# The sort stage of a routed attention block: the product of block marks and token names moves from ScalarE to VectorE

## Chip, core and metric

One core of a Trainium2 chip runs the whole kernel. The metric is the device time of one execution in microseconds (us). The engines are named as the profile names them: PE is TensorE, PEld its weight loads, ACT is ScalarE, DVE is VectorE, POOL is GpSimd and SP is the engine that only issues DMAs and waits.

## What is computed

An attention layer over 32 sequences of 256 tokens with 128 features, a residual and a layer norm; then a layer in which each of the 8192 tokens goes to two of eight experts, again with a residual and a layer norm. Cut to what matters here:

```python
scores = softmax(x @ gate_w.T)                  # x: 8192 tokens of 128 features, 8 experts
top_scores, sel = top_k(scores, 2)              # two experts for each token
order = argsort(sel.T.reshape(-1), stable=True) # tokens grouped by expert
y = grouped_swiglu(x[order % N], counts, w1, w2, w3)
out = zeros.at[order % N].add(y * scores_sorted[:, None])
```

## The kernel before

The kernel has three stages. **Attention** works through the 32 sequences and ends with each token's row (128 features and its eight expert weights) in DRAM and with a bf16 mark for each token of which of the 28 pairs of experts it has chosen. **The sort** turns these marks into a list: sorted by pair, position q of the list gets the name (the row number) of a token. **The main loop** gathers 64 blocks of 128 tokens in that order by indirect DMA, and runs 155 items, each one expert over one block, before the results are scattered back.

The sort has 64 tiles of 128 tokens, one token on each partition, and each token knows its place in the list: `place_blk` is the block and `place_row` the row in the block. DVE works in eight sets of eight tiles (`SETS` and `SET`, loop at L1082). For a set it writes two one-hot tensors: `blkhot` (L1084, 64 blocks by 8 tiles, fp16) marks the block, and `rowhot` (L1089, 128 rows by 8 tiles, fp16) marks the row. ACT then makes `blkval` (L608): for each tile, the tile's column of `blkhot` times `low_f`, a number on each partition that holds the low part of the token's name (1 to 2048). That is one ACT instruction of 64 elements for each tile. PE adds up, for each tile, `rowhot` (weights) times `blkval` (moving) in `list_ps` (L758), which so gets each name at its row and block. The low part starts again after 16 tiles, and each 16 tiles have a column group of their own in `list_ps`; `high_f` adds the high part later.

The four tensors have four buffers each. `set_done` counts PE's finished sets; DVE waits at L1083 before it writes a buffer again, and ACT waits for `blkhot_ready` (L605) and `set_done` (L606). Behind its eight sets DVE makes a count of the pairs that each block holds (`under` L1106 to `scan` L1112), waits for `set_done` of all sets (L1114), and names the tokens of the first eight blocks (`name_tokens`, L1095 to L1103). `token_ready` from there releases POOL's gathers (L476). DVE goes on with the list of items (`count_past`, `list_items`) and with the other 56 blocks' names. PE's first items need a gathered block, turned by PE (L772) and copied by ACT (L615), the weights that ACT copies into `w_now` (L625), and the table of items. ACT loads its Silu table (L601) just before the sort.

`low_f` is made by DVE at L959 before the attention loop, from integers that POOL writes.

Of the kernel before, what the change touches and what calls it, by code (L numbers as in the profile page):

```python
# [7 lines left out]
F16 = mybir.dt.float16  # L8
# [3 lines left out]
ALU = mybir.AluOpType  # L12
ACT = mybir.ActivationFunctionType
X = mybir.AxisListType.X

P = 128
# [3 lines left out]
def wait(engine, semaphore, value):  # L20

    if value > 0:
        engine.wait_ge(semaphore, value)
# [33 lines left out]
def attention_moe(nc, x, w_qkv, gate_w, w1, w2, w3, out):  # L57
    BATCHES, N, D = x.shape
    E, _, H = w1.shape
    C = N // P  # L60
    TILES = BATCHES * C
# [8 lines left out]
    BLOCKS = TOKENS // P  # L70
# [11 lines left out]
    SET = 8  # L82
    SETS = TILES // SET
    LOW = 16
# [29 lines left out]
    with ExitStack() as ctx:  # L114
        def sb(name, shape, dt=F32):
            return ctx.enter_context(nc.sbuf_tensor(name, shape, dt))

        def sem(name):
            return ctx.enter_context(nc.semaphore(name))
# [17 lines left out]
        count_i = sb("count_i", [P, P, SET], I32)  # L137
        count16 = sb("count16", [P, P, SET], I16)
        low_i = sb("low_i", [P, HIGHS, LOW], I32)
        low_f = sb("low_f", [P, TILES])  # L140
        high_i = sb("high_i", [P, HIGHS, BLOCKS], I32)
        high_f = sb("high_f", [P, HIGHS, BLOCKS])
        edge_i = sb("edge_i", [P, 1], I32)
# [62 lines left out]
        place_row = sb("place_row", [P, TILES], I16)  # L206
        blkhot = sb("blkhot", [P, 4, BLOCKS, SET], F16)
        rowhot = sb("rowhot", [P, 4, P, SET], F16)
        blkval = sb("blkval", [P, 4, SET, BLOCKS], F16)
        named = sb("named", [P, HIGHS, BLOCKS])  # L210
        named_one = sb("named_one", [P, HIGHS, BLOCKS])
        token = sb("token", [P, BLOCKS], U32)
# [38 lines left out]
        list_ps = bank[3][:, 0:HIGHS * BLOCKS].rearrange("p (h n) -> p h n", h=HIGHS)  # L251
# [58 lines left out]
        blkhot_ready = sem("blkhot_ready")  # L310
        rowhot_ready = sem("rowhot_ready")
        blkval_ready = sem("blkval_ready")
        set_done = sem("set_done")
# [211 lines left out]
        def _(act):  # L525
# [74 lines left out]

            act.preload_act_table(ACT.Silu)  # L601

            for j in range(SETS):

                act.wait_ge(blkhot_ready, j + 1)  # L605
                wait(act, set_done, j - 3)  # L606
                for t in range(SET):
                    ins = act.activation(blkval[:, j % 4, t, :], blkhot[:, j % 4, :, t], ACT.Copy,  # L608
                                         scale=low_f[:, j * SET + t:j * SET + t + 1])
                ins.then_inc(blkval_ready, 1)  # L610

            def keep_block(n):

                act.wait_ge(turned, n + 1)
                act.activation(xT_all[:, n, :], blkT_ps[n % 2][:, 0:P], ACT.Copy).then_inc(xT_placed, 1)  # L615
# [34 lines left out]
        def _(pe):  # L650
# [102 lines left out]
            for j in range(SETS):  # L753
                pe.wait_ge(rowhot_ready, j + 1)
                pe.wait_ge(blkval_ready, j + 1)
                for t in range(SET):
                    low = (j * SET + t) % LOW
                    ins = pe.matmul(list_ps[:, j * SET // LOW, :], rowhot[:, j % 4, :, t], blkval[:, j % 4, t, :],  # L758
                                    start=(low == 0), stop=(low == LOW - 1))
                ins.then_inc(set_done, 1)  # L760
            pe.wait_ge(scan_ready, 1)
# [51 lines left out]
        def _(ve):  # L813
# [105 lines left out]
            def shifts(g):  # L919

                ve.wait_ge(rstd_ready, g.n + 1)
                ve.scalar_tensor_tensor(out=g.of(shift), in0=g.of(mv)[:, :, 0], scalar=-1.0, in1=g.of(rstd),  # L922
                                        op0=ALU.mult, op1=ALU.mult).then_inc(shift_ready, 1)

            def pick(g):

                ve.wait_ge(rank_ready, g.n + 1)
                ve.tensor_tensor(g.of(picked), rank_ps[:, 0:g.tiles, :], pairhot[:, g.tile:g.tile + g.tiles, :],
                                 ALU.mult)\
                    .then_inc(picked_ready, 1)  # L930

            def place_rows(g):

                ve.wait_ge(picked_ready, g.n + 1)
                ve.tensor_reduce(rank_all[:, g.tile:g.tile + g.tiles], g.of(picked), X, ALU.add).then_inc(ranked, 1)

            def sum_scores(g):

                ve.wait_ge(expd_ready, g.n + 1)
                ve.tensor_reduce(g.of(total), g.of(expd), X, ALU.add).then_inc(total_ready, 1)  # L940

            def invert_sum(g):

                ve.wait_ge(total_ready, g.n + 1)
                ve.reciprocal(g.of(rtotal), g.of(total)).then_inc(rtotal_ready, 1)
# [10 lines left out]
            ve.tensor_copy(code_f[:], code_i[:])  # L956
            row_max(1)
            ve.tensor_copy(count16[:], count_i[:])
            ve.tensor_copy(low_f[:], low_i[:].rearrange("p h l -> p (h l)"))  # L959
            ve.tensor_copy(high_f[:], high_i[:])  # L960
            ve.tensor_copy(edge_f[:, 0:1], edge_i[:])
            ve.tensor_scalar(edge_f[:, 1:2], edge_i[:], float(P), None, ALU.add)
# [41 lines left out]
            def tabled(ins):  # L1004

                made_steps[0] += 1
                ins.then_inc(table, 1)
                ve.wait_ge(table, made_steps[0])
# [56 lines left out]
            with nc.allow_low_precision(reason="whole numbers up to TOKENS"):  # L1065
                tabled(ve.tensor_tensor(start16[:], upto[:], count_ps, ALU.subtract))
                tabled(ve.tensor_tensor(started[:], pairhot[:], start16[:, None, :].broadcast_to([P, TILES, PAIRS]),
                                        ALU.mult))
                pick(two)
                tabled(ve.tensor_tensor(half16[:], started[:, :, 0:PAIRS // 2], started[:, :, PAIRS // 2:PAIRS],  # L1070
                                        ALU.add))
                place_rows(two)
                tabled(ve.tensor_tensor(quarter16[:], half16[:, :, 0:PAIRS // 4], half16[:, :, PAIRS // 4:PAIRS // 2],
                                        ALU.add))
                shifts(two)
                tabled(ve.tensor_reduce(started_f[:], quarter16[:], X, ALU.add))
                ve.wait_ge(ranked, G)
                tabled(ve.tensor_tensor(place[:], started_f[:], rank_all[:], ALU.add))
                ve.tensor_scalar(place_blk[:], place[:], P.bit_length() - 1, None, ALU.logical_shift_right)
                tabled(ve.tensor_scalar(place_row[:], place[:], P - 1, None, ALU.bitwise_and))  # L1080
                sum_scores(two)
                for j in range(SETS):  # L1082
                    wait(ve, set_done, j - 3)  # L1083
                    ve.tensor_tensor(blkhot[:, j % 4], count16[:, 0:BLOCKS, :],  # L1084
                                     place_blk[:, None, j * SET:(j + 1) * SET].broadcast_to([P, BLOCKS, SET]),
                                     ALU.is_equal).then_inc(blkhot_ready, 1)
                    if j == 0:
                        invert_sum(two)
                    ve.tensor_tensor(rowhot[:, j % 4], count16[:],  # L1089
                                     place_row[:, None, j * SET:(j + 1) * SET].broadcast_to([P, P, SET]),  # L1090
                                     ALU.is_equal).then_inc(rowhot_ready, 1)

            def name_tokens(part, lo, hi):

                ve.tensor_tensor(named[:, :, lo:hi], list_ps[:, :, lo:hi], high_f[:, :, lo:hi], ALU.add)\  # L1095
                    .then_inc(named_ready, 1)
                ve.wait_ge(named_ready, part + 1)
                ve.scalar_tensor_tensor(out=named_one[:, :, lo:hi], in0=list_ps[:, :, lo:hi], scalar=0.0,
                                        in1=named[:, :, lo:hi], op0=ALU.is_gt, op1=ALU.mult)\
                    .then_inc(named_one_ready, 1)  # L1100
                ve.wait_ge(named_one_ready, part + 1)
                with nc.allow_low_precision(reason="whole numbers below TOKENS"):
                    ve.tensor_reduce(token[:, lo:hi], named_one[:, :, lo:hi].rearrange("p h n -> p n h"), X, ALU.add)\  # L1103
                        .then_inc(token_ready, 1)
# [130 lines left out]
```

## Time and profile before

| | |
|---|---|
| time, median of 3 runs | 403.5 us (403.23 to 403.86) |
| the profiled execution, device time | 404.86 us |
| its span, first to last instruction | 403.0 us |
| attention | about 0 to 135 us |
| sort, from `place` to the first names | about 140 to 162 us |
| first gathers, first items' tables | about 162 to 171 us |
| main loop on PE | about 171 to 388 us |
| last results out | to 403 us |

PE is busy for 86% of the span, DVE for 69%, ACT for 70% and POOL for 50%. Every instruction has a start and a duration in the trace. On one engine the next instruction can start before the last one's recorded end, so the distance from start to start is what an instruction costs its engine in a row of such instructions. The chain of work that ended last is followed backwards from the last instruction; a wait is put down to the engine that came last.

### The profile page before, as it was taken

What the parts mean: (1) busy time and instruction counts of PE and PEld (TensorE: products, weight loads), DVE (VectorE), ACT (ScalarE), POOL (GpSimd) and SP (SyncE); (2) the same over time, 40 slices, a digit from 0 to 9 for tenths busy, and PEclk for the clock granted to TensorE, in tenths of its full rate; (3) what the DMA queues carried; (4) which work ended last, traced back from release to release, by engine and by line L of the source; (5) the groups of instructions that cost most, each with busy time, mean ns of one, the idle gap of its engine ahead of it and who ended that gap; (6) DMA issues with size and microseconds to landing.
All of it is one profiled execution on the core that took longest, in us unless ns stands there. A gap on an engine that the chain in (4) does not pass through costs nothing.

```text
span 403.0 us, 9898 instructions
## 1 busy us (share of the span) xinstructions
PE 346.7 (86%) x2847; PEld 332.0 (82%) x2847; DVE 278.1 (69%) x1235; ACT 280.2 (70%) x749; POOL 200.1 (50%) x345
## 2 busy tenths in 40 slices
PE   6999999999998023299999999999999999999950
PEld 4888888888887012199999999999999999999950
DVE  2688888888889962734555667776677766777660
ACT  3687887887886499267777777777777777767610
POOL 4023223223223500677772766667666777555682
PEclk9999999999999655579999999999999999999985
DMA  7813123123101100122220111111111111000100
GB/s 213 227 38 95 56 68 95 56 68 96 55 28 58 43 14 0 35 58 57 58 55 23 36 38 37 43 42 34 34 38 37 42 35 35 32 21 28 35 33 13
DMA packets 25891, 21.28 MB, mean 53 GB/s; under 512 B 2920, under 2 KB 23792, under 8 KB 25840
## 3 DMA queue, kind: packets, MB, share of 16 engines
q1 hardware_dynamic: 21744, 12.00, 10.2%
q0 software_dynamic: 4096, 8.66, 8.0%
q8 instruction: 25, 0.41, 0.4%
q14 instruction: 26, 0.21, 0.2%
HBM read 12.00 MB, written 8.65 MB: 51 GB/s over the span
## 4 chain that ended last, share of the span: by engine, by line
PE 68%; DVE 11%; ACT 11%; POOL 3%; issue 3%; DMA 2%; DVEq 0%; SPq 0%; POOLq 0%
PE bank L779 33%; PE bank L788 16%; PE bank L679 5%; ACT blkval L608 5%; PE bank L700 4%; ACT prob L550 3%; DVE hid L842 3%; PE bank L671 2%; PE bank L665 2%; DVE nmax L828 2%; PE bank L689 2%; PE bank L772 2%; DVE stats L851 2%; POOL out_dram L496 2%; DMA rows_all<-rows,token 1%
## 5 line engine op out<-in xcount | busy, mean ns | idle before, releaser
L779 PE MATMUL bank<-xT_all,w_now 128*128 x1240 | 166.1, 278 | 1.0 <-ACT xT_all L615 0.9
L779 PEld LDWEIGHTS bank<-xT_all,w_now 128*128 128x128 f32 x1240 | 153.2, 195 | 1.5 <-issue 1.5
L625 ACT ACTIVATE w_now<-w 128x512 f32 x155 | 96.4, 624 | 10.6 <-issue 7.0
L620 ACT ACTIVATE act<-bank 128x256 f32<-128x256 f32 x155 | 59.5, 384 | 57.7 <-PE bank L779 56.9
L1151 DVE TENSOR_TENSOR gated<-act,bank 128x256 f32<-128x256 f32 x155 | 64.6, 417 | 44.0 <-ACT act L620 41.9
L788 PE MATMUL bank<-w2s,gated 128*128 x620 | 94.5, 275 | 0.1
L476 POOL DMA_INDIRECT rows_all<-rows,token x64 | 62.4, 975 | 39.8 <-DVE token L1103 21.5
L788 PEld LDWEIGHTS bank<-w2s,gated 128*128 128x128 f32 x620 | 81.5, 192 | 0.3 <-issue 0.3
L496 POOL DMA_INDIRECT out_dram<-rows_all,token x64 | 63.9, 999 | 17.3 <-issue 11.3
L1159 DVE SCALAR_TENSOR_TENSOR rows_all<-bank,rows_all 128x128 f32 x155 | 53.8, 347 | 26.5 <-issue 25.5
L679 PE MATMUL bank<-xT,y 128*128 128x256 f32 x128 | 36.2, 407 | 4.5 <-ACT y L538 4.5
L700 PE MATMUL bank<-v,probT 128*128 128x137 f32 x256 | 35.5, 281 | 0.9 <-ACT probT L556 0.9
L700 PEld LDWEIGHTS bank<-v,probT 128*128 128x128 f32 x256 | 32.2, 190 | 1.3 <-ACT probT L556 1.3
L556 ACT ACTIVATE probT<-bank 128x512 f32<-128x512 f32 x32 | 19.0, 594 | 17.4 <-PE bank L689 17.4
L679 PEld LDWEIGHTS bank<-xT,y 128*128 128x128 f32 x128 | 22.2, 193 | 9.7 <-ACT y L538 7.9
L568 ACT ACTIVATE rows_all<-hid,shift,rstd 128x128 f32<-128x128 f32 x64 | 26.4, 494 | 5.2 <-DVE shift L922 5.2
L550 ACT ACTIVATE prob<-bank,nmax 128x256 f32<-128x256 f32 x64 | 26.8, 472 | 1.2
L828 DVE TENSOR_REDUCE nmax<-bank 128x2 f32<-128x512 f32 x32 | 21.9, 683 | 8.1 <-PE bank L679 7.1
L489 POOL TENSOR_TENSOR rstd<-var,minus_half 128x2 f32<-128x2 f32 (+1 forms) x35 | 24.1, 688 | 4.8
L1170 DVE TENSOR_SCALAR rows_all<-rows_all,mv,rstd 128x128 f32<-128x128 f32 x64 | 22.4, 351 | 3.3 <-POOL rstd L489 3.3
L486 POOL TENSOR_TENSOR var<-mv,eps_col 128x2 f32<-128x2 f32 (+1 forms) x35 | 6.7, 193 | 35.0 <-issue 26.6
L671 PEld LDWEIGHTS bank<-wv,xT 128*128 128x128 f32 x128 | 20.8, 198 | 2.2 <-ACT xin L544 0.4
(143 smaller groups left out, 470.8 us busy)
## 6 DMA issues: line engine op xcount, KB each, us to landing
xin<-in_L_attn_x_dram SPq DMA_DIRECT2D x32, 128.0 KB, 2.2
rows<-rows_all SPq DMA_DIRECT2D x15, 272.0 KB, 2.7
w<-in_L_ffn_w_dram SPq DMA_DIRECT2D x2, 1024.0 KB, 8.2
w2s<-in_L_ffn_w_dram SPq DMA_DIRECT2D x2, 512.0 KB, 7.5
rows_all<-rows,token POOLq DMA_INDIRECT x64
out_dram<-rows_all,token POOLq DMA_INDIRECT x64
rows<-rows_all SPq DMA_DIRECT2D x2, 136.0 KB, 1.9
w_in<-in_L_attn_W_qkv_dram SPq DMA_DIRECT2D x1, 192.0 KB
```

The source lines that it names most:

```text
L476: pool.indirect_dma_start(out=rows_all[:, n, :], out_offset=None, in_=rows_dram, in_offset=bass.IndirectOffsetOnAxis(ap=token[:, n:n + 1], ...
L496: pool.indirect_dma_start(out=out_rows, in_=rows_all[:, f, 0:D], in_offset=None, out_offset=bass.IndirectOffsetOnAxis(ap=token[:, f:f + 1] ...
L550: act.activation(prob[:, b % 2, c, :], s_ps[:, c, :], ACT.Exp, bias=nmax[:, b % 2, c:c + 1]).then_inc(prob_ready, 1)
L620: act.activation(act1[:, item % 2], h_ps[item % 2][:, 0:HC * P], ACT.Silu).then_inc(act_ready, 1)
L625: act.activation(w_now[:, item % 4], w13_flat[:, bass.ds(expert, WE)], ACT.Copy).then_inc(w_placed, 1)
L679: ins = pe.matmul(s_ps[:, c, :], y[:, b % 2, c * P:(c + 1) * P], xT[:, b % 2, :], start=True, stop=True)
L700: ins = pe.matmul(o_ps[b % 2][:, c, :], probT[:, b % 2, m, c * P:(c + 1) * P], v[:, b % 4, m, :], start=(m == 0), stop=(m == C - 1))
L779: ins = pe.matmul(h_ps[item % 2][:, c * P:(c + 1) * P], w_now[:, item % 4, c * P:(c + 1) * P], xT_flat[:, bass.ds(column, P)], start=True, ...
L788: ins = pe.matmul(y_ps[item % 4][:, 0:D], gated[:, item % 4, c * P:(c + 1) * P], w2_flat[:, c * D:][:, bass.ds(expert, D)], start=(c == 0) ...
L828: ve.tensor_reduce(nmax[:, b % 2, :], s_ps, X, ALU.max, negate=True).then_inc(nmax_ready, 1)
L1151: ve.tensor_tensor(gated[:, item % 4], act1[:, item % 2], h_ps[item % 2][:, HC * P:2 * HC * P], ALU.mult).then_inc(gated_ready, 1)
L1159: ve.scalar_tensor_tensor(out=rows, in0=y_ps[item % 4][:, 0:D], scalar=rows_flat[:, bass.ds(score, 1)], in1=rows, op0=ALU.mult, op1=ALU.ad ...
```

## The change

The product of marks and names is made by DVE, one instruction for each set of eight tiles instead of one ACT instruction for each tile. The names' low parts are kept as fp16 (`low16`) instead of fp32; whole numbers up to 2048 are exact in fp16. `blkval` gets the layout of `blkhot`, blocks first and tiles innermost, so PE reads a tile's 64 values at steps of eight elements (16 bytes) where they were next to each other. ACT's loop goes. DVE waits for `blkhot_ready` before the product and counts `blkval_ready` up behind it.

```diff
-        low_f = sb("low_f", [P, TILES])
+        low16 = sb("low16", [P, TILES], F16)
-        blkval = sb("blkval", [P, 4, SET, BLOCKS], F16)
+        blkval = sb("blkval", [P, 4, BLOCKS, SET], F16)
...
-            for j in range(SETS):
-
-                act.wait_ge(blkhot_ready, j + 1)
-                wait(act, set_done, j - 3)
-                for t in range(SET):
-                    ins = act.activation(blkval[:, j % 4, t, :], blkhot[:, j % 4, :, t], ACT.Copy,
-                                         scale=low_f[:, j * SET + t:j * SET + t + 1])
-                ins.then_inc(blkval_ready, 1)
...
-                    ins = pe.matmul(list_ps[:, j * SET // LOW, :], rowhot[:, j % 4, :, t], blkval[:, j % 4, t, :],
+                    ins = pe.matmul(list_ps[:, j * SET // LOW, :], rowhot[:, j % 4, :, t], blkval[:, j % 4, :, t],
...
-            ve.tensor_copy(low_f[:], low_i[:].rearrange("p h l -> p (h l)"))
+            ve.tensor_copy(low16[:], low_i[:].rearrange("p h l -> p (h l)"))
...
+                    ve.wait_ge(blkhot_ready, j + 1)
+                    ve.tensor_tensor(blkval[:, j % 4], blkhot[:, j % 4],
+                                     low16[:, None, j * SET:(j + 1) * SET].broadcast_to([P, BLOCKS, SET]),
+                                     ALU.mult).then_inc(blkval_ready, 1)
```

## Rows read from the trace of the kernel before

**Rows 1.** The page: shares of the span, by line, in the chain that ended last.
```profile
PE bank L779 33%; PE bank L788 16%; PE bank L679 5%; ACT blkval L608 5%; PE bank L700 4%; ACT prob L550 3%; DVE hid L842 3%; PE bank L671 2%; PE bank L665 2%; DVE nmax L828 2%; PE bank L689 2%; PE bank L772 2%; DVE stats L851 2%; POOL out_dram L496 2%; DMA rows_all<-rows,token 1%
```

**Rows 2.** The chain in order of time through the sort: start us, us, what.
```profile
141.27 6.11 ACT blkval L608 x21
...
160.57 0.70 PE bank L758 x8
...
161.29 0.20 DVE named L1095
```

**Rows 3.** Waits, 134 to 172 us: who for whom, us, times, longest.
```profile
PE bank L758 <- ACT blkval L608: 19.8, 8, 7.9
...
DVE named L1095 <- PE bank L758: 7.1, 1, 7.1
```

**Rows 4.** DVE's instructions in order of time: start us, us, instruction [idle before].
```profile
134.68 0.15 DVE L895 TENSOR_TENSOR code<-bits 128x2 f32<-128x2 uint32 x1
134.75 0.21 DVE L935 TENSOR_REDUCE rank_all<-picked 128x2 f32<-128x56 f32 x1
...
140.25 0.42 DVE L1084 TENSOR_TENSOR blkhot<-count,place_blk 128x512 f16<-128x512 int16 x1
...
141.25 0.44 DVE L1084 TENSOR_TENSOR blkhot<-count,place_blk 128x512 f16<-128x512 int16 x1
...
142.21 0.41 DVE L1084 TENSOR_TENSOR blkhot<-count,place_blk 128x512 f16<-128x512 int16 x1
142.54 0.68 DVE L1089 TENSOR_TENSOR rowhot<-count,place_row 128x1024 f16<-128x1024 int16 x1
143.15 0.41 DVE L1084 TENSOR_TENSOR blkhot<-count,place_blk 128x512 f16<-128x512 int16 x1
...
152.70 0.23 DVE L1106 TENSOR_SCALAR under<-start,edge_f 64x28 f32<-64x28 f32 x1
...
154.07 0.17 DVE L1112 TENSOR_TENSOR_SCAN scan<-active,zeros 64x8 bf16<-64x8 f32 x1
```

**Rows 5.** Groups of instructions by shape, 134 to 172 us: busy us, mean ns.
```profile
L608 ACT ACTIVATE blkval<-blkhot,low_f 128x64 f16<-128x64 f16 x64 | 19.2, 392 | 0.0
...
L1089 DVE TENSOR_TENSOR rowhot<-count,place_row 128x1024 f16<-128x1024 int16 x8 | 5.5, 682 | 0.0
L758 PE MATMUL bank<-blkval,rowhot 128*128 128x64 f16 x64 | 5.5, 248 | 19.8 <-ACT blkval L608 19.8
L758 PEld LDWEIGHTS bank<-blkval,rowhot 128*128 128x128 f16 x64 | 4.6, 168 | 20.7 <-DVE rowhot L1089 15.2 <-issue 5.4
L1084 DVE TENSOR_TENSOR blkhot<-count,place_blk 128x512 f16<-128x512 int16 x8 | 3.4, 422 | 4.5 <-PE bank L758 4.5
...
L1122 DVE TENSOR_TENSOR past<-cells,item_f 64x1120 f32<-64x1120 f32 x1 | 1.3, 1317 | 0.0
...
L1109 DVE TENSOR_TENSOR among<-has_f,inside 64x224 f32<-64x224 f32 x1 | 0.4, 383 | 0.0
...
L751 PEld LDWEIGHTS bank<-seen,ones 128*128 128x128 bf16 x1 | 0.1, 105 | 2.9 <-DVE seen L916 2.9
```

**Rows 6.** Busy time by stretch: us, PE, PEld, DVE, ACT, POOL, PEclk, DMA share, GB/s.
```profile
135.00:140.00 5.00, 0.38 (x4) 0.25 (x4) 4.54 (x19) 2.00 (x6) 3.23 (x7) 0.50 0.28 85
...
170.64:175.82 5.18, 5.18 (x25) 5.18 (x26) 0.84 (x2) 2.08 (x5) 3.96 (x5) 0.51 0.24 57
175.82:181.00 5.18, 5.18 (x49) 5.18 (x48) 2.36 (x7) 3.62 (x9) 3.96 (x5) 1.00 0.29 65
```

**Rows 7.** Other engines in order of time: SP's last store, PE's first set and first item.
```profile
141.48 0.36 SPq L368 DMA_DIRECT2D rows<-rows_all  x1
...
143.90 0.68 PE L758 MATMUL bank<-blkval,rowhot 128*128 128x64 f16 x8 [7.93 <-ACT blkval L608]
...
170.64 2.07 PE L779 MATMUL bank<-xT_all,w_now 128*128 x8 [0.86 <-ACT xT_all L615]
```

**Rows 8.** The page's DMA issues: the last stores, KB each, us to landing.
```profile
rows<-rows_all SPq DMA_DIRECT2D x2, 136.0 KB, 1.9
```

## The prediction, made before the change was run

> **What bounds the kernel now.** I read the page's chain by line first [rows 1]. Most of it is PE's main loop (lines 779 and 788), which the change doesn't touch. But ACT's line 608, the product in question, stands in the chain with 5% of a span of 403.0 us. An instruction can only give back what the chain holds of it, so I read next the chain in order of time [rows 2]: ACT starts on line 608 at 141.27 and works without a break until its last product is done at about 160.44 (its 64 instructions are busy for 19.2 us, with no idle time before them [rows 5]), PE adds up the last set from 160.57, and DVE starts the names at 161.29. The reader is to see that no other engine appears in these 20 us. The waits say the same from the other side [rows 3]: PE waited 19.8 us for ACT's products, and DVE 7.1 us for PE's last set. So the sort runs at ACT's pace: 64 instructions at about 0.30 us, 2.4 us for a set, for 512 elements that DVE writes in a 0.42 us instruction when it makes blkhot [rows 5].
>
> **What follows the sort.** The names release POOL's gathers; the first items on PE start at 170.64 behind a gathered block and ACT's copy of it [rows 7]. Everything from 161.29 on hangs on the names or on DVE instructions queued behind them, so an earlier start of the names should move all of it as a block. The other thing that the gathers wait for is the last store of rows, which SP issues at 141.48 [rows 7]; such a store lands after 1.9 us [rows 8], so before 144. It isn't next in line.
>
> **Part 1: ACT's 64 instructions go.** 19.2 us of ACT time, all on the path. Behind them on ACT's queue is only the wait for the item table, which DVE writes after the names; ACT reaches that wait earlier and nobody gains by it. No DMA is moved.
>
> **Part 2: DVE gets eight products.** I price the product by blkhot's row: same 512 elements, two-byte inputs and output, one input repeated across the blocks in the same way. Start to start blkhot takes 0.33 us (142.21 to 142.54) and rowhot 0.61 (142.54 to 143.15), and a whole set 0.94 to 0.96 (141.25, 142.21, 143.15) [rows 4]. I take 0.34 for the product. The other end: a product that runs at the pace of four-byte inputs. Between 224 and 1120 elements the fp32 rows grow by (1317 - 383)/896 = 1.04 ns an element, the two-byte rows between 512 and 1024 by (682 - 422)/512 = 0.51 ns [rows 5]; 512 elements at 1.04 ns cost 0.27 us more, so 0.61. Below 0.33 no row supports a price: no two-byte DVE row here grows by less than 0.51 ns. I take the low end since dtype widths, shape and repeat are blkhot's; multiply instead of compare is the only difference.
>
> Sum of the DVE queue: the first set took 1.00 us (140.25 to 141.25, one small reciprocal among it), now 1.34. Seven sets at 0.95 + 0.34 = 1.29 give 9.03. DVE is through its sets at 140.25 + 1.34 + 9.03 = 150.62, if it never waits.
>
> **Part 3: what was hidden and is no longer.** under to scan, the five instructions between the sets and the names, ran from 152.70 inside the 7.1 us that DVE waited for PE [rows 3, 4]. That cover goes: they now stand ahead of the names. From the start of under to the start of scan is 1.37 us; the next instruction can start about 0.1 us after scan's start. So the names start at 150.62 + 1.37 + 0.1 = 152.1.
>
> **Part 4: PE.** The last product is written at about 150.7 (0.42 after its start). PE's last set took from 160.44 to 161.29, that is 0.85, from product to names; so PE is done at 151.55, 0.55 us before DVE asks. PE's set of 0.68 us [rows 7] fits in DVE's 1.29, so the wait for free buffers (line 1083) is met each time and DVE doesn't stall.
>
> The unknown is PE's read of blkval at steps of 16 bytes. The spacing of its matmuls is now (0.68 - 0.248)/7 = 62 ns. Nearest row: the weights rowhot, already read at that step, load in 168 ns, where weights that lie next to each other took 105 at the same granted clock of 0.50 [rows 5, 6], 1.6 times as long. At 1.6 times the spacing is 99 ns and a set 0.94 us: still under 1.29, nothing lost. PE keeps up until 1.29/8 = 161 ns, 2.6 times today's spacing. A gain is excluded: values next to each other are today's case. I take nothing, by the weights' row.
>
> The Trainium skill speaks against this layout: Advanced Engine Details and Errata, section SBUF Cachelines, says that SBUF is read in lines of 16 bytes and that a read which goes to another line each time pays a penalty; the new step puts every value in a line of its own. The weights' 168 against 105 ns agrees in kind; how much the moving side pays no row of this trace shows, and the page gives no figure. By that rule the sum stays as it is up to 2.6 times.
>
> **Part 5: waits and set-up.** DVE's added wait for blkhot_ready has the rest of DVE's queue behind it, and PE waits for that. blkhot is written 0.42 after its start, the product's turn comes at 0.94, so the wait is met. A met wait costs nothing that the rows show: line 935 waits for a result written just before and starts 0.07 us after its predecessor [rows 4]. At up to 0.05 each, two in a set, it would be 0.8 us in all; I take 0. The copy to fp16 instead of fp32 at line 959 is the same small instruction in the set-up: nothing.
>
> **The clock.** From the stretch 135 to 140 us, in which PE is busy for 0.38 of 5 us, until 175.8 PE's granted clock is 0.50, the 1.2 GHz level. It comes back to 2.4 GHz 5.18 us into the dense items: 25 matmuls in those 5.18 us against 49 in the next [rows 6]. The sort will keep PE busier (0.68 of 1.29 us), but 10 us with little for PE still follow before the items, as now. I take the same 5.18 us. If the clock were back at once, the 25 matmuls would take 2.6 us: 2.5 us gained. If it took twice as long: 2.5 us lost.
>
> **Sum.** Names at 152.1 instead of 161.29: 9.2 us. The profiled execution took 404.86 us with a span of 403.0, 1.86 outside it; after the change span 393.8, device time 395.7. It lies 1.36 above the median of 403.5 of the runs shown, so I take the saving off the median: 403.5 - 9.2 = 394.3.
>
> **Rivals.**
> (a) The product goes at the four-byte pace: 8 x 0.27 = 2.1 us more on DVE, 396.4. Against it: the multiply differs from blkhot's compare in the operation alone.
> (b) PE becomes the bound by the 16-byte steps. Past 161 ns the end of the sort is PE's: it starts near 141.8 and needs 64 spacings. At four times (248 ns) that is 157.7, names then: 399.9. The point from which the kernel is slower than before is (161.27 - 141.8)/64 = 304 ns, 4.9 times today's spacing; at six times (372 ns) the names come at 165.6: 407.8. This is the rival on the other side. For it: weights at that step already load slowly. Against it: 1.6 times is what they show.
> (c) The clock comes back later (up to 396.8) or earlier (down to 391.8).
> (d) The change doesn't do what it says: the sort gets faster but the loop's start doesn't follow, since something else releases it. Against it: the trace has nothing pending after 143 us but names and their followers. Time 403.5.
>
> **Chances.** Forecast 394.3, with met waits priced between 0 and 0.8 and the clock within 1 us: 0.74. (a) 0.08. (b) 0.06, of which 0.03 faster than before, 0.01 the same and 0.02 slower. (c) 0.06 later, 0.03 earlier. (d) 0.03, of which 0.02 the same and 0.01 slower. The range takes in the forecast and (a), with 1.5 us below for the clock and part of (c) above: 392.8 to 397.0. A measurement of this kernel tells about 0.2% from no change. Faster 0.94, same 0.03, slower 0.03.
>
> **What would show it.** In the profile after: blkval as eight DVE instructions near 0.42 us each (near 0.69 in (a)); DVE without idle time from 140.25 to the names; no wait of blkhot for PE; PE's eight matmuls of a set within 0.68 to 1.1 us; named at about 152.1, the first line 779 at 161.4. A named later than 153 with DVE idle before it would say (b); an early named with the loop starting late says (d). The prediction is wrong altogether if the main loop's length, from its first item to the end, changes by more than 2 us.

## The result

| | before | changed |
|---|---|---|
| time, median (lowest to highest) | 403.53 us (403.23 to 403.86) | 394.84 us (394.24 to 395.52) |
| profiled execution, device time | 404.86 us | 395.52 us |
| its span | 403.0 us | 393.4 us |
| first blkhot to the names | 21.04 us (140.25 to 161.29) | 11.72 us (140.41 to 152.13) |
| the names to the first item on PE | 9.35 us | 9.04 us |
| first item to the end of the span | 232.4 us | 232.2 us |

The ratio is 0.9768, with a 95% interval of 0.9749 to 0.9788, and stands for 9.4 us; the medians lie 8.7 us apart, a ratio of 0.9785, inside that interval. 394.3 was forecast, 392.8 to 397.0 as the range. Between the two profiled executions the difference is 9.3 us of device time. Nearly all of it lies in one row of the table: the sort is 9.3 us shorter, and what follows moved forward as a block.

The page's chain by line, for the changed kernel; line numbers behind the removed ACT loop are smaller by nine (L779 is now L770), and DVE's product is L1084:

```profile
PE bank L770 34%; PE bank L779 16%; PE bank L670 5%; PE bank L691 4%; ACT prob L550 3%; DVE hid L833 3%; PE bank L662 3%; PE bank L656 2%; DVE nmax L819 2%; PE bank L680 2%; PE bank L763 2%; DVE stats L842 2%; POOL out_dram L496 2%; DMA rows_all<-rows,token 1%; DVE best L860 1%
```

ACT's blkval, 5% of the chain in [rows 1], is gone from it, and no single line has taken its place. The chain in order of time (start us, us, what) shows the end of the sort; it answers to [rows 2]:

```profile
149.14 0.34 DVE blkval L1084
149.48 0.33 DVE blkhot L1075
149.81 0.60 DVE rowhot L1080
150.41 0.34 DVE blkval L1084
150.75 0.15 DVE under L1101
...
152.04 0.17 DVE scan L1107
152.20 0.10 DVE named L1090
...
161.17 2.07 PE bank L770 x8
```

It is one engine's queue from end to end: blkhot, rowhot, product, and then the five instructions that used to run while DVE waited. The groups of instructions by shape, 134 to 165 us of the changed kernel (busy us, mean ns, idle before), answer to [rows 5]:

```profile
L749 PE MATMUL bank<-blkval,rowhot 128*128 128x64 f16 x64 | 9.1, 299 | 6.8 <-DVE blkval L1084 6.0
L749 PEld LDWEIGHTS bank<-blkval,rowhot 128*128 128x128 f16 x64 | 7.2, 148 | 8.6 <-DVE rowhot L1080 6.3 <-issue 2.2
L1080 DVE TENSOR_TENSOR rowhot<-count,place_row 128x1024 f16<-128x1024 int16 x8 | 5.4, 680 | 0.0
...
L1084 DVE TENSOR_TENSOR blkval<-blkhot,low 128x512 f16<-128x512 f16 x8 | 3.3, 417 | 0.0
L1075 DVE TENSOR_TENSOR blkhot<-count,place_blk 128x512 f16<-128x512 int16 x8 | 3.3, 414 | 0.0
```

DVE's three groups have no idle time before them, where blkhot had 4.5 us; the eight products cost 417 ns each, as blkhot does. The other thing to see is PE: the same 64 matmuls are busy for 9.1 us instead of 5.5. In order of time, the end of the last set (start us, us, [idle before]):

```profile
150.34 0.42 DVE L1084 TENSOR_TENSOR blkval<-blkhot,low 128x512 f16<-128x512 f16 x1
...
150.90 1.13 PE L749 MATMUL bank<-blkval,rowhot 128*128 128x64 f16 x8 [0.16 <-DVE blkval L1084]
...
152.13 0.17 DVE L1090 TENSOR_TENSOR named<-bank,high_f 128x32 f32<-128x32 f32 x1
```

Eight matmuls take 1.13 us, 119 ns from one to the next ((1.13 - 0.299)/7), against 62 before [rows 7]. PE ended its last set at 152.03, 0.1 us before DVE asked for it. The change came that close to a new wait.

The chain before held one thing more than the products. ACT's load of the Silu table stood right in front of them (start us, us, what):

```profile
139.97 1.28 ACT L601
```

The first blkhot was written at 140.67 (140.25 and 0.42), and ACT's first product started at 141.27, when the load was done. So up to 0.6 us of what the change gives back was a wait for that load. In the changed kernel it runs from 140.13 beside DVE's sets, and nothing waits for it.

### The profile page after: what moved, and what is told of

It reads as the page before. It is cut to its first block, busy times and chain, and to the rows that moved or that the text cites. A ratio compares the mean times of both kernels' runs of the same rounds, so it can differ in the third digit from the quotient of the medians.

```text
span 393.4 us, 9838 instructions
## 1 busy us (share of the span) xinstructions
PE 350.3 (89%) x2847; PEld 334.5 (85%) x2847; DVE 280.0 (71%) x1243; ACT 260.6 (66%) x685; POOL 199.8 (51%) x345
## 4 chain that ended last, share of the span: by engine, by line
PE 69%; DVE 15%; ACT 6%; POOL 3%; issue 3%; DMA 2%; DVEq 0%; SPq 0%; POOLq 0%
PE bank L770 34%; PE bank L779 16%; PE bank L670 5%; PE bank L691 4%; ACT prob L550 3%; DVE hid L833 3%; PE bank L662 3%; PE bank L656 2%; DVE nmax L819 2%; PE bank L680 2%; PE bank L763 2%; DVE stats L842 2%; POOL out_dram L496 2%; DMA rows_all<-rows,token 1%; DVE best L860 1%
## 5 line engine op out<-in xcount | busy, mean ns | idle before, releaser
L770 PE MATMUL bank<-xT_all,w_now 128*128 x1240 | 166.0, 278 | 1.0 <-ACT xT_all L606 0.8
L770 PEld LDWEIGHTS bank<-xT_all,w_now 128*128 128x128 f32 x1240 | 153.0, 194 | 1.5 <-issue 1.5
L779 PE MATMUL bank<-w2s,gated 128*128 x620 | 94.5, 275 | 0.1
L779 PEld LDWEIGHTS bank<-w2s,gated 128*128 128x128 f32 x620 | 81.5, 192 | 0.3 <-issue 0.3
```

Source lines behind the costliest of these rows:

```text
L770: ins = pe.matmul(h_ps[item % 2][:, c * P:(c + 1) * P], w_now[:, item % 4, c * P:(c + 1) * P], xT_flat[:, bass.ds(column, P)], start=True, ...
L779: ins = pe.matmul(y_ps[item % 4][:, 0:D], gated[:, item % 4, c * P:(c + 1) * P], w2_flat[:, c * D:][:, bass.ds(expert, D)], start=(c == 0) ...
```

## The experiments

The theory: DVE's queue, and nothing else, now sets the start of the names, and what the names gain the kernel gains. Its rivals: PE with its steps of 16 bytes is the bound already; the layout is without effect; the end follows something else than the names. All ratios are against the kernel before on the same chip.

### The product twice

```diff
+                    ve.tensor_tensor(spare[:], blkhot[:, j % 4], low16[...], ALU.mult)
                     ve.tensor_tensor(blkval[:, j % 4], blkhot[:, j % 4], low16[...], ALU.mult)
```

> The changed kernel, with each set's product made twice on DVE, the first time into a spare tile that nobody reads. If DVE's queue paces the sort, each set grows by the product's 0.33 us from 1.27 to about 1.61 us, the names start 8 x 0.335 = 2.7 us later (about 154.8) and the kernel takes 2.7 us more than the changed one: about 397.5. If PE's matmuls on blkval at 16-byte steps (1.13 us a set) already end the sort, DVE's extra work is partly hidden behind them and the time grows by under 1 us: 395 to 396.

397.09 us, ratio 0.9829 (0.9799 to 0.9859); the changed kernel has 0.9768. DVE's first blkhot and the names in order of time:

```profile
139.34 0.42 DVE L1076 TENSOR_TENSOR blkhot<-count,place_blk 128x512 f16<-128x512 int16 x1
...
153.72 0.17 DVE L1094 TENSOR_TENSOR named<-bank,high_f 128x32 f32<-128x32 f32 x1
```

The names start 14.38 us after the first blkhot instead of 11.72: 2.66 us for eight products. The time followed with 0.6%, 2.5 us. DVE's queue is the bound, and PE's longer sets fitted behind it.

### Names in fp32

```diff
-        low16 = sb("low16", [P, TILES], F16)
+        low_f = sb("low_f", [P, TILES])
...
-                                     low16[:, None, j * SET:(j + 1) * SET].broadcast_to([P, BLOCKS, SET]),
+                                     low_f[:, None, j * SET:(j + 1) * SET].broadcast_to([P, BLOCKS, SET]),
```

> The changed kernel, with the low parts of the names kept as fp32 as before the change, so that one of the product's two inputs has four bytes. This prices the prediction's rival of a product at the four-byte pace. If the width of the inputs sets DVE's pace, the product takes 0.61 us start to start (about 0.68 long) instead of 0.33, the names come 2.2 us later and the kernel takes about 397.0. If it doesn't, the time stays at 394.8.

397.14 us, ratio 0.9830 (0.9801 to 0.9859), as expected. The product by shape, in this kernel:

```profile
L1084 DVE TENSOR_TENSOR blkval<-blkhot,low_f 128x512 f16<-128x512 f16 x8 | 5.5, 686 | 0.0
```

686 ns instead of 417, as the prediction's rival (a) had it: one four-byte input is enough for the four-byte pace. The names come 13.86 us after the first blkhot, so the fp16 names are worth 2.1 us of the sort's 9.3.

### The old layout, written by DVE

```diff
-        blkval = sb("blkval", [P, 4, BLOCKS, SET], F16)
+        blkval = sb("blkval", [P, 4, SET, BLOCKS], F16)
...
-                    ins = pe.matmul(list_ps[:, j * SET // LOW, :], rowhot[:, j % 4, :, t], blkval[:, j % 4, :, t],
+                    ins = pe.matmul(list_ps[:, j * SET // LOW, :], rowhot[:, j % 4, :, t], blkval[:, j % 4, t, :],
...
-                    ve.tensor_tensor(blkval[:, j % 4], blkhot[:, j % 4],
+                    ve.tensor_tensor(blkval[:, j % 4].rearrange("p t n -> p n t"), blkhot[:, j % 4],
```

> The changed kernel, with blkval laid out tile after tile as before the change: DVE writes the product at steps of 128 bytes, PE reads each tile's 64 values next to each other. If the 16-byte steps are what stretched PE's set from 0.68 to 1.13 us, it goes back to 0.68. The kernel's time then says what DVE pays for writing at steps: nothing (product 0.33 us start to start) and the time stays at 394.8, since PE's longer set was hidden behind the instructions under to scan; or the four-byte pace (0.61 us), and the names come 2.2 us later: 397.0.

410.46 us, ratio 1.0146 (1.0114 to 1.0179): 1.5% slower than the kernel before, and none of the times expected. DVE in order of time, and then PE's group by shape:

```profile
141.04 2.44 DVE L1084 TENSOR_TENSOR blkval<-blkhot,low 128x512 f16<-128x512 f16 x1
143.11 0.62 DVE L1075 TENSOR_TENSOR blkhot<-count,place_blk 128x512 f16<-128x512 int16 x1
143.65 0.67 DVE L1080 TENSOR_TENSOR rowhot<-count,place_row 128x1024 f16<-128x1024 int16 x1
144.25 2.42 DVE L1084 TENSOR_TENSOR blkval<-blkhot,low 128x512 f16<-128x512 f16 x1
```
```profile
L749 PE MATMUL bank<-blkval,rowhot 128*128 128x64 f16 x64 | 5.5, 248 | 25.4 <-DVE blkval L1084 25.4
```

The half about PE came out: values next to each other bring the 64 matmuls back to 5.5 us. The half about DVE did not: the same product, written at steps of 128 bytes, takes 2.43 us instead of 0.42, and the blkhot behind it 0.62. A set is 3.2 us long (141.04 to 144.25), more than ACT's 2.4. Written in this way, the old layout would have turned the change into a loss: where the product's values lie, and in which order DVE goes through them, is part of what the change costs. The next run keeps the old layout and goes through it in the other order.

### The old layout, read at steps

```diff
-                    ve.tensor_tensor(blkval[:, j % 4].rearrange("p t n -> p n t"), blkhot[:, j % 4],
+                    ve.tensor_tensor(blkval[:, j % 4], blkhot[:, j % 4].rearrange("p n t -> p t n"),
-                                     low16[:, None, j * SET:(j + 1) * SET].broadcast_to([P, BLOCKS, SET]),
+                                     low16[:, j * SET:(j + 1) * SET, None].broadcast_to([P, SET, BLOCKS]),
```

The lines taken out are those of the run above.

> The changed kernel, with blkval laid out tile after tile, and DVE going through the product in that order: it reads blkhot at steps of 16 bytes and writes the product next to each other. Beside the run in which DVE wrote at steps of 128 bytes (2.43 us a product, 410.5) it tells writing at steps from the other layout as such. If writing is what is dear, the product costs 0.61 us start to start (the pace of the fp32 names) or somewhat more, PE's set is 0.68, and the kernel takes about 397.1. If DVE's reads at steps are as dear as its writes, the product is 2.4 us again and the time about 410.

400.75 us, ratio 0.9926 (0.9902 to 0.9951): between the two times expected.

```profile
140.99 1.04 DVE L1084 TENSOR_TENSOR blkval<-blkhot,low 128x512 f16<-128x512 f16 x1
141.95 0.42 DVE L1075 TENSOR_TENSOR blkhot<-count,place_blk 128x512 f16<-128x512 int16 x1
```

A product that reads at steps of 16 bytes and writes in a row costs 0.96 us start to start, 0.62 more than the changed kernel's, and the names come 16.66 us after the first blkhot, 4.9 later. The two profiled executions differ by as much, 400.38 against 395.52 us. By the ratios it is 6.4 us; they come from different chips, each with an interval of about 1 us either way, and the changed kernel's profiled run is the slowest of its four. The product is dearer than the four-byte pace (0.61) and much cheaper than the writes of the run above. The run doesn't settle why. The two differ in the length of the step as well (16 and 128 bytes), and a DVE write at 16 bytes wasn't tried. And the names are read in another way: here each one is repeated for 64 elements in a row, where the changed kernel and the run above go through eight of them side by side. So the 1.04 us belong to the two together, the reads of blkhot at steps and the repeated name, and no run parts them.

### The layout alone, with ACT's products

```diff
-                    ins = act.activation(blkval[:, j % 4, t, :], blkhot[:, j % 4, :, t], ACT.Copy,
+                    ins = act.activation(blkval[:, j % 4, :, t], blkhot[:, j % 4, :, t], ACT.Copy,
-                                    rowhot[:, j % 4, :, t], blkval[:, j % 4, t, :],
+                                    rowhot[:, j % 4, :, t], blkval[:, j % 4, :, t],
```

> The kernel before, with blkval laid out as the change has it: ACT still makes the product tile by tile, but writes it at steps of 16 bytes, and PE reads it at those steps. This is the layout part of the change alone. If the steps are what stretched PE's set from 0.68 to 1.13 us, that shows here too; at ACT's pace of 2.4 us a set all but the last set's 0.45 us is hidden: 403.5 + 0.45 = 404.0, same within 0.2%. If ACT pays for writing at steps as DVE did at 128 bytes, its 0.30 us for a tile grows: each 0.1 us is 6.4 us more.

405.20 us, ratio 1.0021 (1.0006 to 1.0036), a little more than expected.

```profile
L608 ACT ACTIVATE blkval<-blkhot,low_f 128x64 f16<-128x64 f16 x64 | 19.5, 582 | 0.0
L758 PE MATMUL bank<-blkval,rowhot 128*128 128x64 f16 x64 | 9.1, 300 | 17.0 <-ACT blkval L608 17.0
```

PE's 9.1 us are those of the changed kernel, so the steps in its reads make them, whoever writes the tile. Almost all of it hides behind ACT: the names come 21.87 us after the first blkhot, 0.83 later, of which PE's last set explains 0.46 (1.14 us instead of 0.68) and ACT the other 0.37: from the start of its first product to the end of its last it takes 19.5 us instead of 19.2. That is all that ACT's writes at 16 bytes cost in 64 of them.

### The names ahead of the count

The five instructions under to scan go behind `name_tokens(0, 0, FIRST_BLOCKS)`.

> The changed kernel, with the five instructions under to scan moved behind the names of the first eight blocks. They stand for 1.46 us on DVE ahead of the names. If DVE alone is the bound, the names start up to 1.4 us earlier and the kernel takes about 393.4. If PE's last set, now 1.13 us long because of the 16-byte steps, ends just ahead of the names (152.03 against 152.13 in the changed kernel), DVE only swaps work for a wait: names at 152.05, the item table 1.5 us later, and the time stays within 0.5 us of 394.8.

394.68 us, ratio 0.9760 (0.9728 to 0.9793): no difference from the changed kernel. The waits (who for whom, us, times, longest) say why:

```profile
DVE named L1090 <- PE bank L749: 1.3, 1, 1.3
```

The 1.4 us that the move frees on DVE turn into 1.3 us of waiting for PE's last set; the names come 11.66 us after the first blkhot instead of 11.72. The first item starts 20.37 us after it instead of 20.76, which the time doesn't show. PE with its 16-byte steps is the next bound, just behind DVE.

### Two sets back to ACT

ACT makes the products of sets 3 and 7 in the old layout, into a tile of its own; DVE marks their blocks early.

> The changed kernel, with the products of sets 3 and 7 given back to ACT, in the old layout and a tile of their own; DVE marks the blocks of these two sets early (ahead of set 0 and of set 5) so that ACT's 2.4 us for each are done in time. DVE is rid of two products of 0.33 us. If DVE's queue sets the start of the names, they come 0.67 us earlier, and the kernel takes about 394.1. If PE or ACT ends later than DVE, the names wait for PE and the time stays at 394.8 or grows.

394.79 us, ratio 0.9757 (0.9729 to 0.9784), where the changed kernel beside it had 0.9783 (0.9759 to 0.9807). The names come 11.06 us after the first blkhot, 0.66 earlier, as expected; the time's 0.9 us is in keeping with that, but the intervals overlap and don't show it. PE's last set and the names:

```profile
150.22 0.66 PE L760 MATMUL bank<-blkact,rowhot 128*128 128x64 f16 x8
...
151.08 0.17 DVE L1121 TENSOR_TENSOR named<-bank,high_f 128x32 f32<-128x32 f32 x1
```

The old layout has a share in this. Set 7 is one of ACT's two, so PE reads it next to each other, in 0.66 us instead of 1.13. With the steps it would have ended at about 151.35 (an estimate: 150.22 and 1.13), and the names would have waited for PE.

### The clock at the first items

The changed kernel once more gave 395.66 us, ratio 0.9783, and a profile whose span is 1.0 us shorter than the first one's.

> The changed kernel itself once more, beside the three that follow and on the same chip, so that their small differences have something to stand against. Expected: 394.8 (394.2 to 395.6), with the names at about 152.1 and the first item on PE about 9.0 us later. The time from the first item to the return of PE's granted clock to 1.00 (4.6 us in the first profile, 5.2 before the change) may differ; if that is what spreads the times of one kernel over 1.3 us, the profile with the shorter stretch has the shorter span.

Busy time by stretch (us, PE, PEld, DVE, ACT, POOL, PEclk, DMA share, GB/s), first the changed kernel's first profile, then this one:

```profile
161.17:165.50 4.33, 4.33 (x20) 4.33 (x21) 0.42 (x1) 1.32 (x4) 3.42 (x4) 0.50 0.24 64
165.50:166.00 0.50, 0.50 (x5) 0.50 (x4) 0.39 (x1) 0.50 (x3) 0.20 (x2) 0.72 0.21 49
166.00:168.00 2.00, 2.00 (x20) 2.00 (x19) 0.71 (x3) 1.27 (x5) 1.70 (x2) 1.00 0.28 70
```
```profile
160.90:163.50 2.60, 2.60 (x12) 2.60 (x13) 0.01 (x1) 0.39 (x1) 1.99 (x3) 0.50 0.24 54
163.50:164.00 0.50, 0.50 (x5) 0.50 (x5) 0.41 (x1) 0.41 (x1) 0.50 (x1) 0.75 0.58 139
164.00:166.00 2.00, 2.00 (x20) 2.00 (x19) 0.61 (x2) 1.78 (x6) 1.39 (x3) 1.00 0.20 47
```

The first items begin at 161.17 and 160.90, at the 1.2 GHz level in both, and the 2.4 GHz level comes back 4.6 and 2.9 us later (a stretch at 0.72 is at the higher level for 0.44 of its time). From the first item to the end it is 232.2 and 231.5 us: 1.7 us less at the lower level, 0.7 us less to the end. The other 0.3 us of the span lie ahead of the first item. A longer stretch at the lower level goes with a longer way to the end in the other runs too: 5.3 us at the lower level and 232.6 to the end with the product read at steps, 3.2 and 231.7 with the product made twice. In the next run PE is kept at work before the items:

```diff
+            def fill(n):
+                for _ in range(n):
+                    pe.matmul(bank[0][:, 0:P], ident[:], w_in[:, 0, :], start=True, stop=True)
```

> The changed kernel, with 23 matmuls whose result nobody reads put where PE waits between the sort and the items: 14 ahead of its wait for the second part of the item table, 6 between the first two blocks, 3 behind them. It prices the granted clock at the start of the items. The theory (the level follows what PE did just before) gives a clock back at 1.00 when the items start or soon after, and up to 2.3 us less: 392.5 to 394. If only the items themselves bring it back, the return stays 4 to 5 us behind the first item and the time at 394.8, or slightly above where the added matmuls stand in the way of the blocks.

393.30 us, ratio 0.9715 (0.9692 to 0.9739). By stretch, and then PE in order of time (the item table's second part, the first item):

```profile
158.00:159.00 1.00, 1.00 (x8) 1.00 (x8) 0.61 (x2) 0.00 (x0) 0.69 (x2) 0.61 0.26 52
159.00:160.00 1.00, 1.00 (x10) 0.81 (x9) 0.40 (x2) 0.17 (x1) 0.69 (x2) 1.00 0.06 17
```
```profile
159.31 0.22 PE L765 MATMUL bank<-npast,ones 64*1 64x140 bf16 x1
...
161.75 1.06 PE L778 MATMUL bank<-xT_all,w_now 128*128 x8
```

The clock is back at 1.00 before the first item, and from there to the end it takes 230.6 us instead of 231.5 to 232.2. The first item itself is 0.6 us late in this profile: the 14 added matmuls stood in PE's queue ahead of the second item table, which came 1.9 us later behind the names than in the changed kernel. A smaller fill, with two sets on ACT as above:

> The changed kernel with two of the variants together: ACT makes the products of sets 3 and 7 (names 0.67 us earlier), and matmuls whose result nobody reads fill PE's waits between the sort and the items, now 8, 5 and 2 of them instead of 14, 6 and 3, since the 14 held up PE's second item table by some 2 us and the first item by 0.6. If the two add up, the names start 11.05 us after the first blkhot, the first item 9.1 us behind them at a granted clock of 1.00, and the kernel takes 0.7 + 2.3 + up to 0.6 us less than the changed one: about 391.8 to 392.6 beside 395.2. If the smaller fill no longer brings the clock back before the items, about 394.5.

392.76 us, ratio 0.9726 (0.9696 to 0.9755). Names 11.05 us after the first blkhot, first item 9.05 behind them, 230.45 us to the end. The two ratios, from different chips, didn't show the gain of one over the other, so both ran once more side by side:

> The changed kernel with PE's waits before the items filled by 14, 6 and 3 matmuls, as in the run e6, now beside the one that also gives two sets to ACT. Against the kernel before it should show the same ratio as then (0.9715, 0.9692 to 0.9739).

> The changed kernel with sets 3 and 7 on ACT and the smaller fill of 8, 5 and 2 matmuls, as in the run e9, on the same chip as the larger fill alone. By the profiles its names come 0.67 us earlier and its first item another 0.7 us earlier after the names (9.05 against 9.74 us), with the granted clock at 1.00 in both: 1.2 to 1.4 us less than the larger fill alone. If the two take the same time, the earlier start is lost again behind the first items.

393.56 us (0.9752, 0.9727 to 0.9777) and 392.69 us (0.9721, 0.9699 to 0.9744). The version with both is the fastest here, 10.8 to 11.2 us below the kernel before, and twice gave nearly the same; its lead over the larger fill alone is 0.9 us on this chip, less than the 1.2 to 1.4 expected, and the intervals overlap. The profile of the larger fill says where the rest went (by stretch, then its first item):

```profile
155.50:156.00 0.50, 0.50 (x5) 0.50 (x4) 0.50 (x1) 0.50 (x2) 0.49 (x1) 0.64 0.00 0
```
```profile
160.31 1.15 PE L778 MATMUL bank<-xT_all,w_now 128*128 x8 [0.23 <-issue]
```

This time its clock came back at 155.9, 3.2 us behind the first added matmul instead of 5.3, so that the fill ran through sooner, and the first item came 9.15 us behind the names instead of 9.74. What a fill of 14 costs the first item, 0.6 or 0.1 us, went with the moment of the return. The version with both, PE before and in the first item:

```profile
152.70:158.00 5.30, 5.16 (x23) 4.74 (x24) 5.02 (x14) 2.47 (x5) 4.38 (x4) 0.50 0.15 37
158.00:159.00 1.00, 1.00 (x9) 0.96 (x8) 0.96 (x6) 0.00 (x0) 0.69 (x2) 0.79 0.14 31
160.13:162.00 1.87, 1.87 (x16) 1.87 (x17) 0.19 (x1) 0.47 (x2) 1.56 (x2) 1.00 0.31 75
```

## Why the prediction was right

- **What bounded the kernel.** ACT's 64 products on the chain, no other engine in these 20 us: right. The saving came from where the chain showed it, and the stage behind it (first item to end, 232.4 and 232.2 us) didn't change. The up to 0.6 us behind ACT's table load are in the sum without being named, since it starts at DVE's first blkhot.
- **DVE's eight products.** 0.34 us each, priced by blkhot: measured 0.33 to 0.34 in the chain, and 2.66 us for eight more of them. The end of the range, 0.61, was the right price for a four-byte input, as the run with fp32 names shows.
- **The uncovered instructions.** Names at 152.1 forecast, 152.13 measured, the first item at 161.4 against 161.17. A part of that agreement is luck: the profiled run's first blkhot started 0.16 us later than before, and counted from there the names took 11.72 us, where the forecast has 11.85. Without the 1.5 us of under to scan in the sum it would have said 150.6; in the run that moves them away PE's last set stands there instead.
- **PE's reads: the term that was mis-sized.** The prediction took 99 ns at most from the weights' 168 against 105 ns, and a set of 0.94; it is 119 ns and 1.13 us. That is also outside the 0.68 to 1.1 us that the prediction named as its own sign. The row was a poor witness. The 64 weight loads of 168 ns fill only 4.6 us, so they overlap, where the load of 105 stood by itself; and with their layout unchanged they went from 168 to 148 ns, so their 168 wasn't a price of the step. PE was to be done 0.55 us before DVE asks; it was 0.1. Nor was the margin as wide as the prediction had it. 161 ns is where PE falls behind from set to set, but by its own sum the last set already holds up the names from about 141 ns on (0.55 us over seven spacings, 79 ns each, on top of 62). The measured 119 stayed under that, and so the time held. The Trainium skill's rule (Advanced Engine Details and Errata, section SBUF Cachelines: a read that goes to another 16-byte line each time pays) agrees with what was measured: 62 to 119 ns by the steps alone, in the changed kernel and with ACT's products alike. No run has a step between 2 and 16 bytes, so it isn't shown that it is the line that counts.
- **A bound set too low.** For the product the prediction took the four-byte pace, 0.61 us, as the worst end. It holds for this layout. In the old layout the same product cost 0.96 or 2.1 us start to start, and the latter is the slower kernel that the prediction had looked for on PE's side.
- **The clock.** Taken as unchanged, 5.2 us, with 2.5 us of time either way. It came back 4.6 and 2.9 us after the first item in two profiles of the changed kernel, so the first lay near the forecast and the second didn't; no run shows that the change had a part in it. A clock that is back at once was priced at 2.5 us; the fills show 1.6 to 1.9 (230.5 us from the first item to the end against 232.2 and 232.4).
- **Median and profile.** 9.2 us taken off the median gave 394.3; the median fell by 8.7, the profiled time by 9.3, and the ratio stands for 9.4. The changed kernel's four runs lie in two pairs, 394.2 and 395.5, with a mean granted clock of 0.948 to 0.949 in the lower pair and 0.942 to 0.945 in the upper. The half microsecond that is missing in the median is no larger than this spread, and the clocks fit a return that comes earlier in one pair than in the other; a profile is there for one of the four alone.

## What to carry to other kernels

Where a chain shows one engine making small pieces of what another engine makes whole, price the whole by the neighbour that has its shape, and add what ran under the removed wait: here 0.34 us a set and 1.5 us once, right to a tenth. Then ask who is next: the engine that reads the new layout came within 0.1 us of being the bound, and moving the count out of the names' way bought no time that the runs can tell. And treat a layout as part of the price: the same 512 products took 0.42 us, 0.69, 1.04 or 2.43, by the width of one input and the order in which the elements are read and written.

## What the runs showed of the hardware

- A matmul of 64 fp16 columns read at steps of 16 bytes, at the 1.2 GHz level: 119 ns from one to the next, against 62 with the columns next to each other.
- A DVE product of 512 fp16 elements: 0.42 us in a row, 0.69 with one fp32 input, 1.04 with one input read at steps of 16 bytes and the other repeating each value 64 times, 2.43 with writes at steps of 128 bytes, and then 0.62 instead of 0.42 for the blkhot behind it. 64 ACT products of 64 elements took 19.5 us with writes at steps of 16 bytes, against 19.2 with writes in a row.
- A busy PE is not yet a PE at the higher level. In the changed kernel PE was busy with the sort's fp16 matmuls for 4.46 of these 5 us and stayed at 0.50, where the fp32 matmuls of the items or of the fill were followed by the return, 2.9 to 5.9 us after their first. The type, the shape, the steps and the gaps all differ between the two, and no run parts them:

```profile
145.00:150.00 5.00, 4.46 (x34) 3.52 (x33) 5.00 (x13) 0.00 (x0) 0.00 (x0) 0.50 0.00 0
```
